# A new order of the work in a step, and three experts multiplied ahead of the loop

## The edit

Experts 0 to 2 are multiplied before the loop, in 24 slices of one matmul each that take the places of `keep_warm`, into PSUM bank 7; VectorE copies both halves at once into `prod`. Ten of the steps host one expert each, and steps 1, 4, 6, 9 and 11 none; three are still left for after the loop. The weights get a third buffer, and loads 0 and 1 are issued ahead of the context and the stacks of the ramp. On TensorE the first quarter of the scores of b + 2 and the first half of the next expert move to the end of step b, the transposed scores are emitted by half (`sides`) with projections in between, and the Gram product goes ahead of the last values. VectorE and ScalarE follow the same sequence; the last two steps are written out apart. The scratch size of dynamic DMA is set to 1024.

The schedule and the order of the ring:

```diff
             return [0 <= b + i < B for i in (0, 1, 2, 3, -1)]
 
 
-        HOSTS = [b for b in range(B) if b not in (0, 6, 11)]
-        LATE = range(len(HOSTS), B)
-
-
-        ring_uses = []
-        for b in range(-2, B + 1):
-            project = 0 <= b + 2 < B
-            for present, batch, names in ((b in HOSTS, b, "prod0"), (project, b + 2, "xT q v0 k0 v1 k1"),
-                                          (b in HOSTS, b, "prod1"), (project, b + 2, "v2")):
-                if present:
-                    ring_uses += [(name, batch) for name in names.split()]
+        EARLY = 3
+        LIGHT = (1, 4, 6, 9, 11)
+        HOSTS = [b for b in STEPS if b not in LIGHT]
+        LATE = range(EARLY + len(HOSTS), B)
+        LOAD_AT = {EARLY + i: b for i, b in enumerate((1, 2, 3, 5, 6, 8, 10, 11, 12, 13, 14, 15))}
+
+        def host(e):
+
+            return HOSTS[e - EARLY]
+
+        def expert(b):
+
+            return EARLY + HOSTS.index(b)
+
+
+        ring_uses = [(name, b) for b in range(3) for name in "xT q v0 k0 v1 k1 v2".split()]
+        for b in range(B):
+            if 1 <= b < B - 2:
+                ring_uses += [(name, b + 2) for name in "xT v0 q k0 v1 k1".split()]
+            if b in HOSTS:
+                ring_uses.append(("prod1", b))
+            if 1 <= b < B - 2:
+                ring_uses.append(("v2", b + 2))
+            if b + 1 in HOSTS:
+                ring_uses.append(("prod0", b + 1))
         ring_place = {use: (4 + i % 2, i // 2) for i, use in enumerate(ring_uses)}
```

The loads (SyncE):

```diff
                 def load_experts(e):
 
-                    if 2 <= e < LATE[-1]:
-                        bk, n = ring("prod1", HOSTS[e - 2])
-                        sp.wait_ge(ring_full[bk], n + 1)
-                    sp.dma_start(e1[:, e % 2], w1T[e]).then_inc(e_loaded[e % 2], 16)
-                    sp.dma_start(e2[:, e % 2], w2[e]).then_inc(e_loaded[e % 2], 16)
+                    if e >= SLOTS:
+                        if e - SLOTS < EARLY:
+                            sp.wait_ge(gram_full, 1)
+                        else:
+                            bk, n = ring("prod1", host(e - SLOTS))
+                            sp.wait_ge(ring_full[bk], n + 1)
+                    sp.dma_start(e1[:, e % SLOTS], w1T[e]).then_inc(e_loaded[e % SLOTS], 16)
+                    sp.dma_start(e2[:, e % SLOTS], w2[e]).then_inc(e_loaded[e % SLOTS], 16)
 
                 def load_context_weights(staged, loaded_sem, *weights):
 
@@ -387,7 +407,11 @@
                     sp.wait_ge(ctx_mix, b if b > 3 else 1)
                     load_context(sp, b % B, ctx_loaded)
 
+                load_experts(0)
+                load_experts(1)
                 next_context(3)
+                sp.wait_ge(wparts_ready, 5)
+                load_experts(2)
                 store_queries(0)
                 sp.dma_start(gate[:, 0:2], g_xattn.partition_broadcast(128)).then_inc(loaded, 16)
 ...
-                sp.wait_ge(wparts_ready, 5)
-                load_experts(1)
                 for b in range(B):
                     if 1 <= b < B - 1:
                         for h in range(2):
@@ -419,8 +440,9 @@
                             next_context(b + 3)
                     if 1 <= b < B - 2:
                         store_queries(b + 2)
-                    if b in HOSTS and HOSTS.index(b) + 2 < B:
-                        load_experts(HOSTS.index(b) + 2)
+                    for e in LOAD_AT:
+                        if LOAD_AT[e] == b:
+                            load_experts(e)
                     if b == 1:
                         sp.dma_start(xs[:, 6:8, :], x[6:8].rearrange("b s d -> s b d")).then_inc(x_pairs[1], 16)
```

VectorE, new and kept lines of the step (removed ones are not shown):

```diff
+                dve.wait_ge(gram_full, 1)
+                nc.vector.tensor_copy(prod[:], bank(7, 2, D)).then_inc(gram_added, 1)
+
+                maxima(2, 0)
+                if 1 in HOSTS:
+                    add_product(1, 0)
+
 ...
+                for b in STEPS[:-1]:
                     attend, peak, project, prepare, finish = stages(b)
                     t = b - 1
+                    divide(t)
+                    maxima(b + 1, 1)
                     if project:
                         bias_queries(b + 2)
                     if b == B - 2:
                         add_product(b, 1)
+                    maxima(b + 1, 2)
+                    maxima(b + 1, 3)
                     if project:
                         key_remainder(b + 2, 0)
+                    split(b + 1)
+                    first_residual(t)
                     if prepare:
                         if b + 3 in (4, 6):
                             dve.wait_ge(x_pairs[(b - 1) // 2], 16)
                         if b + 3 >= 8 and b % 2:
                             dve.wait_ge(x_pairs[(b - 5) // 2 % 2], 16 * ((b - 1) // 4 + 1))
                         norm(b + 3, 0, ln1_stat, ln1_var)
+                    need(dve, xsum_done, t + 1)
+                    norm_apply(t, 1, ln2_rstd, xl2_ready)
+                    spread(b + 1)
                     if t == B - 3:
                         dve.wait_ge(tail_full, tail("qf", t) + 1)
                         nc.vector.tensor_tensor(qall[:, :, 0:S], bank(7, 4, S), bqfs[:].unsqueeze(2).broadcast_to([128, 4, S]),
                                                 ALU.add).then_inc(tail_free, 1)
+                    remainder(t)
                     if project:
                         key_remainder(b + 2, 1)
                     if prepare:
                         next_apply(b + 3)
                     if b in HOSTS and b < B - 2:
                         add_product(b, 1)
+                    dve.wait_ge(tail_full, tail("gram", t) + 1)
+                    if t == 0:
+                        nc.vector.tensor_copy(gram[:], bank(7, 2, D)).then_inc(tail_free, 1)
+                    else:
+                        nc.vector.tensor_tensor(gram[:], bank(7, 2, D), gram[:], ALU.add).then_inc(tail_free, 1)
+                    if b < B - 2:
+                        maxima(b + 2, 0)
                     if prepare or b == B - 3:
                         split_mix(dve, b + 3, ctx_hi, ctx_mix)
```

TensorE ahead of the loop and in a step (in the loop without the removed lines):

```diff
+
+                def early_product(n):
+
+                    for mo, e, k in itertools.islice(early_slices, n):
+                        if mo == 0 and k == 0:
+                            pe.wait_ge(e_loaded[e], 32)
+                        last = nc.tensor.matmul(bank(7, 2, D)[:, mo, :], e1[:, e, k, 128 * mo:128 * mo + 128], e2[:, e, k, :],
+                                                start=e == 0 and k == 0, stop=e == EARLY - 1 and k == 3)
+                        if (mo, e, k) == (1, EARLY - 1, 3):
+                            last.then_inc(gram_full, 1)
 ...
                 scores(0, 3)
-                keep_warm(3)
+                early_product(2)
                 transpose_x(2)
-                keep_warm(3)
+                early_product(2)
                 queries(2)
                 scores(1, 0)
-                keep_warm(8)
+                early_product(5)
                 values_of(2, 0)
                 pe.wait_ge(selected, 7)
                 put_parts(0)
+                early_product(2)
                 scores(1, 1)
                 keys_of(2, 0)
                 values_of(2, 1)
@@ -1519,137 +1563,152 @@
                 keys_of(2, 1)
                 values_of(2, 2)
                 scores(1, 3)
-                keep_warm(8)
-                tscores(0, 0)
+                early_product(5)
+                tscores(0, 0, 0, 1)
                 put_parts(1)
-                keep_warm(4)
-                tscores(0, 1)
-                keep_warm(4)
-                tscores(0, 2)
-                keep_warm(4)
```

```diff
+                early_product(3)
+                tscores(0, 1, 0, 1)
+                early_product(2)
+                tscores(0, 2, 0, 1)
+                early_product(3)
+
+                scores(2, 0)
+                values(0)
+                if 1 in HOSTS:
+                    expert_product(1, 0)
+
 ...
+                for b in STEPS[:-2]:
                     t = b - 1
+                    transpose_o(t)
+                    transpose_x(b + 2)
+                    scores(b + 1, 1)
+                    values_of(b + 2, 0)
+                    transpose_back(t)
+                    queries(b + 2)
+                    scores(b + 1, 2)
+                    first_layer(t)
+                    scores(b + 1, 3)
+                    keys_of(b + 2, 0)
+                    second_layer(t)
+                    tscores(b, 0, 0, 1)
+                    put_parts(b + 1)
+                    values_of(b + 2, 1)
+                    tscores(b, 1, 0)
+                    keys_of(b + 2, 1)
+                    tscores(b, 1, 1)
+                    tscores(b, 2, 0)
                     if b in HOSTS:
                         expert_product(b, 1)
+                    tscores(b, 2, 1)
+                    gram_product(t)
+                    values_of(b + 2, 2)
+                    scores(b + 2, 0)
```

(94 more changed lines are left out.)

278 lines of the change are left out of this document (84 added, 194 removed).

## What the kernel has to compute

```python
x = x + tanh(g_xattn[0]) * L0_xattn(layernorm(x), ctx)   # 16 heads of 16, then relu(o W1 + b1) W2 + b2
x = x + tanh(g_ffn[0])   * L0_ffn(layernorm(x))          # batch norm of q over ALL tokens, top-k experts
x = x + tanh(g_xattn[1]) * L1_xattn(layernorm(x), ctx)   # 8 heads of 64
x = x + tanh(g_ffn[1])   * L1_ffn(layernorm(x))

def L1_ffn(x, w1, w2):
    mid = einsum('amh,ehn->aemn', x, w1)
    return einsum('aemn,enh->amh', mid, w2)              # = x @ sum over e of (w1[e] @ w2[e])
```

## Where the time went without the edit

| | |
|---|---|
| time, median of 3 runs | 438.85 us |
| the profiled execution: its own time | 438.1 us |
| its span on the slowest core (core 4) | 436.4 us |
| spans of the 8 cores | 433.8 to 436.4 us |
| TensorE matmul busy (PE) | 414.5 us, 95% |
| TensorE weight load busy (PEld) | 357.8 us, 82% |
| VectorE busy (DVE) | 313.2 us, 72% |
| ScalarE busy (ACT) | 216.9 us, 50% |
| GpSimd busy (POOL) | 123.1 us, 28% |
| chain that ended last | PE 69%, DVE 18%, ACT 9%, issue 3%, POOL 1% |
| mean granted clock of TensorE, cores 0-3 / 4-7 | 1.000 / 0.996 |

### One profiled run, no edit

How to read it: one execution, slowest core, us unless ns; L and a number is a source line. 1 busy time by engine, 2 the same in 40 slices (tenths; PEclk the granted TensorE clock), 3 DMA queues, 4 the chain that set the end, 5 groups by cost and what they waited for, 6 DMA issues and landing times.

```text
span 436.4 us, 10536 instructions; the slowest of 8 cores (433.8 to 436.4 us)
## 1 busy us (share of the span) xinstructions
PE 414.5 (95%) x4165; PEld 357.8 (82%) x4165; DVE 313.2 (72%) x665; ACT 216.9 (50%) x473; POOL 123.1 (28%) x206
## 2 busy tenths in 40 slices
PE   7898999999999999999999999999989999999996
PEld 7787888888888978888888878888878878977785
DVE  4588487878787787878787877878672346998432
ACT  4433445546373737455463648364444453615450
POOL 6343133314132234323151333423100211710100
PEclk9998999999999999999999999999999999999999
DMA  7378995956768597649677698639681240300000
GB/s 184 101 200 176 295 253 155 217 161 168 179 168 236 143 245 200 159 131 241 167 190 177 177 221 203 161 100 209 197 223 62 69 151 1 98 1 2 0 2 19
DMA packets 44280, 65.87 MB, mean 151 GB/s; under 512 B 6904, under 2 KB 38856, under 8 KB 44232
## 3 DMA queue, kind: packets, MB, share of 16 engines
q1 hardware_dynamic: 43400, 64.58, 56.7%
q10 hardware_dynamic: 832, 0.63, 0.5%
HBM read 40.64 MB, written 6.76 MB: 109 GB/s over the span
## 4 chain that ended last, share of the span: by engine, by line
PE 69%; DVE 18%; ACT 9%; issue 3%; POOL 1%; DVEq 0%; ACTq 0%; POOLq 0%
PE psum L1474 11%; PE psum L1353 9%; PE psum L1440 7%; PE psum L1585 7%; PE psum L1422 7%; PE psum L1603 6%; ACT prob L691 6%; DVE mx L937 6%; PE psum L1401 4%; PE psum L1482 4%; PE psum L1669 2%; PE psum L1734 1%; PE psum L1714 1%; DVE marked L1196 1%; PE psum L1557 1%
## 5 line engine op out<-in xcount | busy, mean ns | idle before, releaser
L937 DVE TENSOR_REDUCE mx<-psum 100x4 f32<-100x1444 f32 (+1 forms) x72 | 106.7, 1491 | 18.5 <-PE psum L1401 18.3
L691 ACT ACTIVATE prob<-psum 120x800 f32<-120x800 f32 (+1 forms) x96 | 75.3, 843 | 25.6 <-PE psum L1422 25.6
L1422 PE MATMUL psum<-qstack,kstack 128*122 128x200 f32 x384 | 56.4, 283 | 1.0 <-ACT prob L691 0.3
L1422 PEld LDWEIGHTS psum<-qstack,kstack 128*122 128x122 f32 x384 | 48.4, 186 | 5.0 <-ACT prob L691 3.6
L1474 PE MATMUL psum<-e 128*128 128x256 f32 x208 | 50.6, 386 | 0.0
L1474 PEld LDWEIGHTS psum<-e 128*128 128x128 f32 x208 | 37.5, 190 | 6.2 <-issue 2.1
L1353 PE MATMUL psum<-wctx,cparts 128*122 128x256 f32 x240 | 41.0, 301 | 0.4 <-DVE cparts L226 0.2
L1440 PE MATMUL psum<-prob,v 120*32 120x100 f32 (+1 forms) x1536 | 36.5, 250 | 0.0
L536 POOL TENSOR_TENSOR qm<-qT,pairmask 128x400 f32<-128x400 f32 x16 | 13.9, 871 | 79.8 <-DVE qT L926 79.8
L1353 PE MATMUL psum<-cparts,wctx 128*128 128x362 f32 x160 | 34.6, 347 | 1.6 <-DVE klo L918 1.6
L1440 PEld LDWEIGHTS psum<-prob,v 120*32 120x32 f32 (+1 forms) x1536 | 32.9, 109 | 2.3 <-issue 0.5
(11 more groups left out here) (262 smaller groups left out, 747.2 us busy)
## 6 DMA issues: line engine op xcount, KB each, us to landing
kstack<-khi SPq DMA_DIRECT2D x128, 90.5 KB, 4.5
qstack<-qout SPq DMA_DIRECT2D x48, 200.0 KB, 6.6
e<-in_w1T SPq DMA_DIRECT2D x16, 512.0 KB, 5.0
e<-in_w SPq DMA_DIRECT2D x16, 512.0 KB, 6.6
qout<-qparts SPq DMA_DIRECT2D x16, 400.0 KB, 4.6
kstack<-klo SPq DMA_DIRECT2D x64, 90.5 KB, 4.2
ctx<-in_ctxT SPq DMA_DIRECT2D x15, 361.0 KB, 4.5
xs<-in_x SPq DMA_DIRECT2D x6, 200.0 KB
```

The costliest lines, as they stand in the source:

```text
L691: nc.scalar.activation(prob[0:MSIZE[mc], mc, 8 * h:8 * h + 8, :].rearrange("p (g j) s -> p g (j s)", g=2), psum[0:MSIZE[mc], 2 * h:2 * h + ...
L937: nc.vector.reduce_max(mx[:, 4 * q + 2 * c + a:4 * (q + heads):4], psum[0:S, q:q + heads, 0:M], AX.X).then_inc(quad_free, 1)
L1422: last = nc.tensor.matmul(bank(2 * h + q // 2, 4 * S, parts=MWIDE)[:, 2 * S * (q % 2):2 * S * (q % 2) + 2 * S], kstack[:, b % 2, h, q, chu ...
```

## Measured

New time over old: 0.9865, so faster.

The changed kernel takes 0.9865 of the time before (95% interval 0.9828 to 0.9902): 5.9 us less than 438.62 us, about 432.7 us. The gain is clear of the noise and smaller than 2%. The runs behind this ratio scatter more than those of the kernel before: 429.94 and 434.81 us here, 430.52 to 436.51 us when it ran again (0.9873, interval 0.9814 to 0.9932), where the kernel before stays within about 2 us. Two more of its runs, at 469 and 470 us, one of the kernel before, at 493.45 us, and single runs of later experiments had four cores or more at a lower granted clock; they are left out of the ratios, and make the plain median of these four runs 451.88 us.

A forecast was written before the change was run, and what follows sets the result against it. TensorE was taken to bound the steps. From 438.85 us, 9.4 came off for three products, 0.5 was added for delayed stacks and 1.5 for new waits, and 1 was recovered from old waits: 430.5 us, range 425 to 436.

The forecast's parts named there:

- the sign: Whole kernel: faster, 430.5 us against 438.85; chances 0.48 faster by over 2%, 0.48 within 2%, 0.04 slower by over 2%.
- The sum: Whole kernel: 438.85 - 9.4 + 0.5 + 1.5 - 1 gives 430.5 us.
- two terms that were wrong in size: Steps without an expert: 1.5 us lost to new waits; new sequence takes back a third of the old 2.9 us.
- three expert products left the steps: Steps of the loop: three products at 3.1 us each leave TensorE's sequence, taking off 9.4 us.
- TensorE bounds the steps: Steps, 54.40 to 333.00 us: TensorE busy 270.93 of 278.60 us, VectorE 218.44, ScalarE 148.95.
- The feared wait for VectorE: In each of 14 steps: new order adds some 0.7 us, about 10 us, eating the gain; time 440 us.
- A product is worth 3.1 us and costs nothing ahead of the loop: Ahead of the loop: 24 slices, 9.4 us, replace 34 warm-up products busy 9.2 us; that stretch keeps its length.
- the expert loads alone: Ahead of the loop: expert loads issued before the first query and key stacks may delay these by 0.5 us.
- What doesn't come back in light steps: Steps without an expert: TensorE waits for VectorE's maxima; three new ones lose 4.3 us in old sequence, 1.5 in new.
- What the new order brings: Steps without an expert: earlier first maximum and interleaved projections leave a third of 4.3 us, recover a third of 2.9.

## Afterwards

### Why the prediction was right, and where it was not

The forecast was 430.5 us, with 425 to 436 us as its range; measured were 0.9865 of 438.62 us, about 432.7 us. The time lies in the range and the sign was right. The sum came close in part by luck: two terms that were wrong in size offset each other, and a third effect was missing. Below, `spread` is a VectorE instruction that stands once in each step, a step of the loop runs from one to the next, and a light step is one without an expert.

**The main cause, as forecast: three expert products left the steps.** With the old order of work and these three products moved ahead of the loop (with their loads and a third weight buffer) the kernel took 432.77 us, 0.9855 of before: all of the gain that the whole change shows. With only the new order it took 436.24 us, 0.9926.

**TensorE bounds the steps: right.** It was busy 20.00 us in a step of 20.34 us before and 19.84 us in one of 20.07 us after. The feared wait for VectorE of some 0.7 us in every step of the new order didn't come: TensorE was idle for 0.23 us in this step. The forecast took a stretch of 19.53 us for a step; a step with an expert was 20.34 us, with VectorE busy for 16.16 and not 15.35 us. Its sum doesn't use this.

**A product is worth 3.1 us and costs nothing ahead of the loop: right in the sum, not in the rows.** The slices were busy 12.2 us where the warm-up products had been busy 9.2. But they replaced waits as well, and the `spread` that closes the ramp came at 43.9 us before and 44.4 us after (medians of the cores), 0.5 us later, the size that was forecast for the expert loads alone: the first `spread` came 0.9 us later (33.2 and 34.2 us), and some of it was made up behind it. Part of the compensation wasn't foreseen: before the change TensorE waited 1.06 us for a maximum in the ramp, and on core 4 the next matmuls ran at a granted clock of 0.50 (five matmuls in 1.88 us where they take 1.10). Filled with slices this long wait is gone, and the stretch between the first two `spread` instructions takes 10.2 us on every core where it took 10.2 to 11.4.

**What doesn't come back in light steps: sized too small, and put down to one engine.** The forecast left 1.5 us of new waits for VectorE's maxima in three new light steps and 1.9 of the 2.9 us it had read for the two old ones, 3.4 us in all. In the new order TensorE waits for ScalarE instead: 0.62 us for the copy of the attention output, 0.54 us for an exponential and 0.2 us for VectorE behind it. A light step saves 1.6 to 2.0 us of 3.1 us, less than in the old order (2.1 us), so five of them leave 5.5 to 7.5 us. Nor was the copy alone what held them: with 0.6 us of other work put ahead of the instruction that waits for it, the steps took 252.27 us in place of 252.34, and the wait was back as 0.38 us for a maximum and 0.22 us for the division. By the trace such a step is held by a round trip through three engines.

**What the new order brings: sized too small.** The forecast gave it the recovery in light steps only. It shortened a step that has an expert by 0.27 to 0.42 us (in the one of 20.07 us TensorE was idle for 0.23 us in place of 0.34, and busy for 19.84 us in place of 20.00, which no run explains), and what follows the steps by 0.75 us. Alone it shortened 13 of the steps from 259.8 to 256.1 us; the move alone shortened them to 254.6 us, and both together to 252.3 us, 7.5 us in all. The step before these didn't gain: it took 20.02 us before, 19.09 us with the move alone and 19.98 us with both. So the steps gave 7.5 us, where the forecast's terms are worth some 9 us.

**What was missing: a wait for instructions.** On an undisturbed core the whole change is worth 6 to 8.5 us of span, and its best runs took 429.94 and 430.52 us, what the sum said. In the other four runs behind the ratios one to four cores lose 2 to 7 us more, and the slowest core is the time. In 8 of 16 profiled cores TensorE stood still for 0.3 to 2.4 us at one instruction, with 1698 matmuls before it, and released by no semaphore in the trace. After a wait of 1.29 us the granted clock was 0.57 over 5 us (near the lower of its two levels, 1.2 GHz), which turned it into a loss of 4.7 us; after one of 1.21 us the clock stayed at 1.00, and 1.6 us were lost.

What ended the wait stands among the DMA transfers: on all eight of these cores TensorE went on 1.3 to 1.6 us after a transfer of 16 KB on an instruction queue had landed. Two experiments moved one side each. With 1 MB less to load just ahead of it the transfer landed earlier (103.4 to 104.3 us after the third `spread`, in place of 105.6 to 108.9) and the wait was gone on all eight cores. With the transfers left alone, and 92 fewer instructions at the start of TensorE's stream, the transfer landed as late (105.9 to 108.3 us), but the matmul behind it came only 5.6 to 8.0 us after it: the wait was gone too, with the DMA engines busy 0.99 from 160 to 170 us on core 4, and the 13 steps took 252.0 to 252.15 us on all cores. So it arises where a delivery of instructions meets a burst of other transfers. Each of the two is one profiled run of eight cores, and single cores were slow in unprofiled runs of both (433.4 and 435.6 us), so this cures one place and not the kernel for good. The old order with the same loads shows no such wait (spans of 428.3 to 430.6 us); its DMA engines were busy 0.81 from 165 to 170 us on core 0, where the changed kernel's were busy 1.01. Together with the step that didn't gain, this wait is why the whole change measures no faster than the move alone.

The Trainium skill, in "Runtime: NRT & Kernel Launch", section "Instruction fetch mechanics", says that an engine's instructions come in blocks of 16 KiB, 256 instructions, through a DMA queue of its own, and that crossing a block is mostly hidden. The first part fits this profile: 33 transfers on an instruction queue, 0.54 MB in all and 16 KB each, beside 8194 matmuls and weight loads, 32 blocks of 256 and two more, and 32 transfers beside 8102 with the shorter stream. The second holds for most blocks here, and not for the one at 172 us.

### What to carry to other kernels

Taking work off a bounding engine pays in full only while that engine stays the bound: measure what the lightest step in the old trace saves (here 2.1 of 3.1 us) and price the new ones by it. Before filling a gap that the trace names, follow what is behind it: moving 0.6 us of work into a wait of 0.62 us changed nothing, since a round trip through three engines set the step. Look at all cores and at several runs, not only at the median. When a wait of "issue" (the profile shows nothing that the engine waits for) stands at the same instruction on changing cores, look whether a transfer of the engine's instruction queue lands just before it ends; here fewer instructions ahead of it removed it at its place, and so did fewer transfers around it.

### What the runs showed of the hardware that was not expected

A long unrolled stream of instructions has places where its delivery can be late. Here TensorE stood still for 0.3 to 2.4 us when the DMA engines had been busy 0.84 or more over some 10 us, and went on 1.3 to 1.7 us after a 16 KB transfer of its instruction queue had landed. A busy share as high doesn't always bring the wait: core 0 of the first profiled run of the changed kernel had 0.98 from 160 to 170 us and none. The loss was 2.2 to 3.7 times the wait on the four cores where the granted clock fell behind it (to 0.51 to 0.69 over 5 us).

One VectorE instruction, with two inputs in SBUF, took 1.40 us in the old order and 0.59 us in the new. In the old order it started together with GpSimd's subtraction, in the new one as that ended. VectorE's group on core 0 in the steps, before and then after, and one instance of the two instructions side by side, before and then after:

```profile
L226 DVE SCALAR_TENSOR_TENSOR cparts<-cparts,negupper,ctx 128x362 fp32r<-128x362 f32 x13 | 18.2, 1400 | 18.2 <-ACT cparts L216 18.2
```
```profile
L243 DVE SCALAR_TENSOR_TENSOR cparts<-cparts,negupper,ctx 128x362 fp32r<-128x362 f32 x13 | 7.7, 589 | 0.0
```
```profile
109.76 1.40 DVE L226 SCALAR_TENSOR_TENSOR cparts<-cparts,negupper,ctx 128x362 fp32r<-128x362 f32 x1 [1.37 <-ACT cparts L216]
109.81 0.96 POOL L221 TENSOR_TENSOR cparts<-ctx,cparts 128x362 fp32r<-128x362 f32 x1 [3.21 <-ACT cparts L216]
```
```profile
109.92 0.59 DVE L243 SCALAR_TENSOR_TENSOR cparts<-cparts,negupper,ctx 128x362 fp32r<-128x362 f32 x1
109.06 0.96 POOL L238 TENSOR_TENSOR cparts<-ctx,cparts 128x362 fp32r<-128x362 f32 x1 [4.34 <-ACT cparts L233]
```

The order of work decides it, not the place of the experts: 1399 ns with the move alone, 588 ns with the new order alone. So 0.81 us of VectorE's 1.40 us in each step went with the overlap and was not the instruction's own work. As TensorE bounds the steps, what this is worth in time was not measured. The Trainium skill, in "SBUF — State Buffer", section "Who interferes with whom", says that a VectorE instruction with two SBUF inputs contends with a GpSimd instruction that reads SBUF. By that rule, the trace agrees: 1400 ns together, 589 ns apart.
